# Post-norm transformer layer with an FP4 feed-forward: order of two GpSimd operations in the last stage

## The diff under test

In GpSimd's program of the last stage, in step t = 2, quantised x of group n + 2 is issued ahead of quantised h of tile 1 of group n + 1; before, it came after it. No other engine's program is changed, and neither are the operations and their waits.

```diff
                     for t in range(TT):
                         if has(n, 1):
                             scale_h(n + 1, t)
+                        if has(n, 2) and t == 2:
+                            quantised_x(n + 2)
                         if has(n, 1) and t:
                             quantised_h(n + 1, t - 1, 1 - half)
                         if has(n, 2) and t == 0:
                             scale_x(n + 2)
                         if has(n, -1) and t == 1:
                             last_norm(n - 1, 1 - half)
-                        if has(n, 2) and t == 2:
-                            quantised_x(n + 2)
                         if has(n, 3) and t == 0:
                             add_bias(n + 3, 1 - half, ...)
```

## The computation

```python
def fp4_quant_dequant(x):
    xb = x.reshape(shape[:-1] + (shape[-1] // BLOCK, BLOCK))
    scale = jnp.maximum(jnp.max(jnp.abs(xb), axis=-1, keepdims=True) / 6.0, 1e-12)
    xn = xb / scale
    idx = jnp.searchsorted(_MID, jnp.abs(xn))
    return (_GRID[idx] * jnp.sign(xn) * scale).reshape(shape)
...
x = _layernorm(x + attention(x))
gate = fp4_linear(x, w_gate)          # 256 -> 704
y = fp4_linear(x, w_up)
h = jax.nn.silu(gate) * y
x = _layernorm(x + fp4_linear(h, w_down))   # 704 -> 256
```

## The kernel as it stood

| | |
|---|---|
| time, median of 3 runs | 1827.32 us (1827.32 to 1829.35) |
| profiled execution | 1827.54 us, span 1825.6 us |
| TensorE matmul busy | 1728.8 us (95%) |
| VectorE busy | 1493.1 us (82%) |
| ScalarE busy | 950.5 us (52%) |
| GpSimd busy | 623.1 us (34%) |
| granted TensorE clock | 0.991 |

### Profiler output for the unedited kernel

How to read it: one execution, slowest core, us unless ns; L and a number is a source line. 1 busy time by engine, 2 the same in 40 slices (tenths; PEclk the granted TensorE clock), 3 DMA queues, 4 the chain that set the end, 5 groups by cost and what they waited for, 6 DMA issues and landing times. The chain is left out here.

```text
span 1825.6 us, 31213 instructions
## 1 busy us (share of the span) xinstructions
PE 1728.8 (95%) x10436; PEld 935.0 (51%) x10436; DVE 1493.1 (82%) x4738; ACT 950.5 (52%) x1284; POOL 623.1 (34%) x739
## 2 busy tenths in 40 slices
PE   6988999999999999999999999879999999999997
PEld 3555544444444444434444344456666666666665
DVE  7688678888888888888888886488888888888876
ACT  3544556666666666666666667433333343333331
POOL 7766621011011110110200102256555546555543
PEclk9999999999999999999999999899999999999999
DMA  5887645254455545464454622010010000010001
GB/s 176 236 234 213 181 104 94 52 107 74 84 86 80 99 72 94 79 89 83 86 87 72 105 60 72 24 46 3 28 42 23 23 23 23 30 39 23 11 12 35
DMA packets 141795, 141.77 MB, mean 78 GB/s; under 512 B 52704, under 2 KB 106080, under 8 KB 141664
## 3 DMA queue, kind: packets, MB, share of 16 engines
q1 hardware_dynamic: 141664, 140.12, 35.9%
HBM read 87.89 MB, written 42.99 MB: 72 GB/s over the span
## 5 line engine op out<-in xcount | busy, mean ns | idle before, releaser
L370 DVE CUSTOM_DVE_ANT_0 masked<-mx,future 128x512 bf16<-128x512 f32 (+3 forms) x1464 | 733.7, 552 | 124.9 <-PE mx L342 117.3
L1137 ACT ACTIVATE pt<-st 128x1024 f32<-128x1024 f32 (+2 forms) x640 | 581.9, 940 | 315.0 <-PE st L1048 213.3
L1495 PE MATMUL psum<-hold,xqT 128*128 128x352 f32 x1024 | 318.6, 464 | 13.3 <-DVE h L1743 6.4
L1064 PE MATMUL oo<-pt,vg 128*32 128x512 f32 (+3 forms) x3072 | 314.0, 496 | 0.4 <-ACT pt L1137 0.4
L1045 PE MATMUL st<-hold 99*128 99x512 bf16 (+3 forms) x1152 | 297.4, 328 | 0.9
L342 PE MATMUL mx<-hold 96*128 96x512 bf16 (+3 forms) x1080 | 282.0, 329 | 15.2 <-DVE mneg L370 10.0
L1495 PEld LDWEIGHTS psum<-hold,xqT 128*128 128x128 f32 x1024 | 191.0, 192 | 115.5 <-DVE hold L1702 8.4
L342 PEld LDWEIGHTS mx<-hold 96*128 96x128 bf16 x1080 | 90.1, 97 | 233.7 <-DVE mneg L370 165.2
L391 POOL CAST mparts<-mneg 128x32 bf16<-128x32 f32 x32 | 6.7, 209 | 555.4 <-DVE mneg L379 543.5
L1048 PE MATMUL st<-identb,future 128*128 128x128 bf16 x1024 | 195.9, 220 | 0.0
L1518 PE MATMUL psum<-hold,hT 128*128 128x256 f32 (+1 forms) x768 | 188.7, 387 | 0.0
(11 more groups left out here) (132 smaller groups left out, 2169.9 us busy)
## 6 DMA issues: line engine op xcount, KB each, us to landing
hold<-qk_parts SPq DMA_DIRECT2D x288, 128.0 KB, 6.0
qk_parts<-parts SPq DMA_DIRECT2D x128, 192.0 KB, 2.9
attn<-in_x SPq DMA_DIRECT2D x16, 512.0 KB, 5.3
v_gated<-vp SPq DMA_DIRECT2D x16, 512.0 KB, 3.9
vraw<-v_gated SPq DMA_DIRECT2D x32, 256.0 KB, 5.2
attn<-oT SPq DMA_DIRECT2D x256, 32.0 KB
rs<-inverse_sums SPq DMA_DIRECT2D x32, 256.0 KB
hold<-in_x SPq DMA_DIRECT2D x16, 512.0 KB, 4.2
```

What stands on the lines that cost most here:

```text
L370: dve.tensor_tensor_reduce(out=env["masked"][:, bank_of(e), at:at + w], in0=bank[:, at:at + w], in1=mask, scale=-1.0, scalar=-MASKED, op0= ...
L1064: mm = pe.matmul(OO[32 * j:32 * j + 32, at:at + w], vg[:, G % VRING, kt, 32 * j:32 * j + 32], pt[:, s % RING, j, 0:w], start=(kt == 0), st ...
L1137: act.activation(pt[:, s % RING, heads[0]:heads[-1] + 1, 0:w], unit(u), ACT.Exp, scale=EXP_SCALE).then_inc(exp_done, 1)
L1495: mm = pe.matmul(psum[:, bank + part, 0:HALF], xqT[:, k, t * P:(t + 1) * P], w[:, k, part * HALF:(part + 1) * HALF], start=(k == 0), stop= ...
```

## Forecast, written ahead of the run

The prediction took TensorE to set the last stage's pace, with quantised h on the path through product and projection. 15 turns x 1.9 us = 28 us more gave 1855 us, between 1842 and 1862; slower by over 0.2% had chance 0.91.

## Measured

The edit cost 1.6% of the run time.

The changed kernel takes 1859.42 us (median of 4 runs, 1859.05 to 1860.05) beside 1828.34 us for the kernel before on the same chip: 31 us more. The ratio on record is 1.0158, with a 95% interval of 1.0142 to 1.0174; it is not the quotient of these two medians. The profiled execution has a span of 1857.7 us, 32.1 us longer than before. TensorE's instructions, VectorE's and ScalarE's stand in the same order as before; only GpSimd's differ.

The account below looks back on a forecast made before the run.

Parts of the forecast that it names:

- What lies on the path: Last stage, tile turn: output projection waits for product h, held by quantised h (1.39 us); quantised x is off the path.
- Exclusion: VectorE's rounding steps and GpSimd's multiplications seem to exclude each other: 2.29 us beside the other engine, against 1.22 and 1.39.
- The size of a turn: From 1483.4, 1.78 + 1.93 + 1.39 = 5.1 us in line; product and projection start 1.9 us later per turn.
- Nothing behind them has room to give it back: Behind product and projection, TensorE has almost no idle time, so the 1.9 us stays: 15 x 1.9 = 28 us.
- The other side: Operations overlap freely, earlier x relieves transposes, 0.2 us delay hidden: about 1825 us; faster over 0.2% 0.03, within 0.2% 0.06.

## Review

### Why the prediction was right, and where its sum was not

The main cause of the 31 us: quantised x, put in front of quantised h, and VectorE's rounding of h did not run at the same time. The second rounding step of h took 2.50 us instead of 0.89 while quantised x ran, so quantised h ended, and the last product of the group with the projection behind it started, 1.61 us later at each of 15 turns: 24 us. A measured turn is 40.68 us long instead of 39.06.

- *What lies on the path.* The prediction took the chain of rounding, quantised h, product and projection to set the turn, and quantised x to have room. That held, though it speaks of the turn from tile to tile and the turn is that of a group, once in four tiles. With four buffers for h, so that the product no longer waits for quantised h, the projection's wait fell from 1.8 to 0.91 us, and the changed order cost 14.9 us instead of 31. About half of the price thus came with that wait, the lower clock behind it included; the other half is mainly VectorE, late in its own queue after the held step.
- *Exclusion.* It was read from one rounding step that took 2.29 us beside a multiplication of GpSimd, where one of the same shape, issued ahead of that multiplication, took 1.22 us. That held, and it accounts for the whole 1.61 us of a turn. With only half of quantised x (1.06 us) in front, a piece that would have been over before quantised h could start, the kernel still took 1843.03 us beside 1829.95, and the step took 1.63 us. With a fill of 1.76 us in front instead, which reads nothing, and quantised x back behind, the rounding step beside the fill kept its 0.88 us and the kernel took 1829.87 us. The Trainium skill, SBUF — State Buffer, section "Who interferes with whom", says that a VectorE instruction with two SBUF inputs contends with a GpSimd instruction that reads SBUF, not with one that only writes it. By that rule the multiplication holds the rounding step and the fill does not; the traces agree (2.50 us beside quantised x, 0.88 us beside the fill), though no run here separates reading from multiplying.
- *The size of a turn.* Here the sum was off: 1.9 us a turn was forecast, the full length of quantised x, and 1.61 us were measured. The sum put whole durations end to end. In the trace the held instruction's record starts at issue and the two overlap by a little at each hand-over: after the first rounding step of h ended (1496.97), quantised x was over in 1.79 us, not 1.93, and after quantised x (1498.76) the second step was over in 0.74 us, not 0.89.
- *A term that was missing.* "Nothing behind them has room to give it back" was right for the 1.61 us, all of which shows in the length of a turn, but the sum stopped at 15 turns and left out TensorE's clock. Behind waits of 1.74 to 1.82 us, four of 13 projections ran at 1.2 GHz and took about 3.6 us instead of 1.99, which made their turns 0.9 to 1.2 us longer still. The end of the kernel, 3.8 us longer, has stretches at a clock of 0.58 and 0.59; up to about 1.3 us of that can come without the changed order, since kernels in the order of before, one with the fill in front and one with four buffers, took 63.6 and 63.7 us there beside 62.4. That makes about 8 us on top of 15 x 1.61 = 24 us.
- *The total.* 1855 us was forecast and 1859.42 measured. That the two lie so near is in part luck: the oversized turn (4 us too much) and the missing clock (8 us) partly cancelled: the mechanism was right, two terms of the sum were not.
- *The other side.* That the two would overlap freely and leave 1825 us did not come true, and earlier transposes of x could not have paid: TensorE's order puts them behind the projection, and the projection was the late one.

### What to carry to other kernels

Before moving an operation of GpSimd into its idle time, look at what VectorE does in that time: where both read tiles in SBUF, as the rounding steps and quantised x do here, the move can take most of its length out of VectorE too (1.61 of 1.93 us), and an idle gap in one timeline is not free room. Ask also what the operation behind it releases; here a buffer wait (h with two buffers) carried the delay to TensorE, and four buffers halved the price. When TensorE gains a wait at each turn, allow for a lower clock behind it, beside the wait itself.

### What the runs showed of the hardware that was not expected

- Waits of nearly the same length left TensorE at either clock: behind 1.81 us the projection took 3.59 us at 1502.09 and 1.99 us at 1339.45. With waits of 0.8 to 0.95 us (changed order with four buffers, or half of x in front) none of the 13 projections from 1250 us on was slow. Which of the long waits are followed by the lower clock was not settled.
- A multiplication of GpSimd held VectorE's rounding step for the length that it has alone, less 0.32 us: at 1.93 us (held for 1.61) as at 1.06 us (held for 0.74).
- A fill by GpSimd of 2000 columns took 1.76 us, less than the 2.5 us that the fill of 256 columns in 0.32 us had suggested.
